# Item preparation and weight folding moved in a graph-and-experts kernel, h kept in PSUM, results scattered into the output

### What is the reference?

```python
def gnn(x, src, dst, edge_weight, edge_attr, ...):      # x is layer-normed before
    x_norm = layernorm(x, ln_g, ln_b)
    q, k, v = x_norm @ Wq.T + bq, x_norm @ Wk.T + bk, x_norm @ Wv.T + bv
    dk, dv = silu(edge_attr @ Wdk.T + bdk), silu(edge_attr @ Wdv.T + bdv)
    attn = silu(sum(q[dst] * k[src] * dk, axis=1)) * cosine_cutoff(edge_weight)
    agg = segment_sum(v[src] * dv * attn[:, None], dst, num_segments=x.shape[0])
    return x + agg @ Wo.T + bo

def ffn(xt, ...):                                       # 8 experts, the best 2 for each row
    top_p, top_idx = top_k(softmax(xt @ Wr + br), 2)
    weights = top_p / top_p.sum(-1, keepdims=True)
    xe = normalised(xt)[None] * ln_g[:, None] + ln_b[:, None]
    h = gelu(einsum('end,edh->enh', xe, W1) + b1)       # 256 -> 1024
    y = einsum('enh,ehd->end', h, W2) + b2              # 1024 -> 256
    return (weights[:, :, None] * y_of_the_two).sum(1)

x = x + gnn(layernorm(x), src, dst, ...)
x = x + ffn(layernorm(x), ...)
```

### Which lines change?

First stage: the weights are loaded ahead of the rows, and folded before the first statistics; the per-tile ranges are spread over the partitions by TensorE products into `proj` instead of a DRAM round trip; the bias products follow those. A chunk's item numbers are kept in a second tile (`tab_kept`), so that only the copy to the store's tile waits for the last store, three tiles later; its stores are issued in two parts. `agg` is cleared by ScalarE in seven pieces instead of by GpSimd. Edge stage: three slots of `kv_in` are used for its weights, now the last three instead of the first. Expert stage: `xe` and `h` are written to and read from PSUM in place, tags are copied later in a group, and the sums go straight into `out`, with the rows of empty slots left out by a bounds check.

```diff
                 for k in range(7):
-                    sp.dma_start(xt[:, k * G:(k + 1) * G, :], x_rows[:, k * G:(k + 1) * G, :]).then_inc(s_x[k], 16)
                 sp.dma_start(wqkv[:, :, :], a["wqkv_t"].rearrange("(c p) n -> p c n", p=P)).then_inc(s_w, 16)
...
+                for k in range(7):
+                    sp.dma_start(xt[:, k * G:(k + 1) * G, :], x_rows[:, k * G:(k + 1) * G, :]).then_inc(s_x[k], 16)
...
                 def between(c, u):
-                    if u == 4 and not (isinstance(c, int) and c == 0):
-                        store_chunk(c - 1)
+                    if not (isinstance(c, int) and c == 0):
+                        if u == 3:
+                            store_tiles(c - 1)
+                        elif u == 4:
+                            store_metas(c - 1)
...
-                pool.wait_ge(s_res, 16 * NT)
-                pool.memset(agg, 0.0).then_inc(s_const, 1)
...
             def _(act):
-                act.wait_ge(s_blocks, 1)
-                for k in range(2):
-                        act.dma_start(range_rows[k].rearrange("(c p) -> p c", p=P), block_f[:, k, :]) \
-                            .then_inc(s_rng_st, 16)
-                act.wait_ge(s_rng_st, 32)
-                act.dma_start(ranges[:, :, :], range_rows[:, 0:ET].unsqueeze(0).to_broadcast([P, 2, ET])) \
-                    .then_inc(s_rng, 16)
...
                 store_res(NT - 1)
+                act.wait_ge(s_res, 16 * NT)
+                act.sem_inc(gate, 1)
+                for k in range(7):
+                    act.activation(agg[:, k * G * D:(k + 1) * G * D], ones[:, 0:1].to_broadcast([P, G * D]), ACT.Copy,
+                                   scale=0.0).then_inc(agg_blank, 1)
                 act.wait_ge(s_count, 1)
                 with act.Fori(CH_IN, more_chunks(act)) as k:
                     turn_weights(k)
...
                 tile_ranges()
+                fold_weights()
                 for k in range(7):
+                    if k == 1:
+                        block_ranges()
+                    elif k == 4:
+                        item_counts()
                     dve.wait_ge(s_x[k], 16)
...
-                    if k == 4:
-                        block_ranges()
-                    elif k == 5:
-                        item_counts()
...
-                def keep_tiles(k):
+                def keep_tiles(link):
+                    link(dve.tensor_copy(tab_kept[:, :], tab_i[:, :]))
+
+                def give_tiles(k):
                     dve.wait_ge(chunk_stored, 64 * k + 64)
-                    dve.tensor_copy(tab_out[:, :], tab_i[:, :])
-                    dve.tensor_copy(rel_b[0:CH, :], metas[0:CH, 1, :]).then_inc(metas_made, 1)
+                    dve.tensor_copy(tab_out[:, :], tab_kept[:, :])
+                    dve.tensor_copy(rel_b[0:CH, :], metas[0:CH, 1, :]).then_inc(tiles_given, 1)
...
                     if u == 0:
                         if begun:
-                            keep_tiles(k - 1)
+                            keep_tiles(link)
...
                     elif u == 3 and begun:
+                        give_tiles(k - 1)
                         cut_off(k - 1, link)
...
+                for k in range(2):
+                    for i in range(FULL + 1):
+                        mm = pe.matmul(proj[:, k, i * P:(i + 1) * P], block_f[:, k, i:i + 1].to_broadcast([P, P]),
+                                       ident[:, :], start=True, stop=True)
+                    mm.then_inc(s_rng, 1)
+                pe.wait_ge(s_meets, 1)
+                bias_products()
...
-            w_in = kv_in[:, 0, :]
-            b_in = kv_in[:, 1, :]
-            b_hi = kv_in[:, 2, :]
+            w_in = kv_in[:, U - 1, :]
+            b_in = kv_in[:, U - 2, :]
+            b_hi = kv_in[:, U - 3, :]
...
-                            pool.indirect_dma_start(acc, bass.IndirectOffsetOnAxis(ap=row_i[:, k:k + 1], axis=0),
-                                                    weighed[:, k, :], None, compute_op=ALU.add) \
+                            pool.indirect_dma_start(out, bass.IndirectOffsetOnAxis(ap=row_i[:, k:k + 1], axis=0),
+                                                    weighed[:, k, :], None, bounds_check=NT * P - 1,
+                                                    oob_is_err=False, compute_op=ALU.add) \
...
-                for k in range(7):
-                    rows = slice(k * (NT // 7) * P, (k + 1) * (NT // 7) * P)
-                    sp.dma_start(out[rows, :], acc[rows, :]).then_inc(out_stored, 16)
-                sp.wait_ge(out_stored, 16 * 7)
...
-                            act.activation(h[:, j, :], h_ps[:, j, :], ACT.Gelu,
+                            act.activation(h_ps[:, j, :], h_ps[:, j, :], ACT.Gelu,
...
-                        act.activation(h_hi[:, 2 * b:2 * b + 2, :], h[:, 2 * b:2 * b + 2, :], ACT.Copy) \
+                        act.activation(h_hi[:, 2 * b:2 * b + 2, :], h_ps[:, 2 * b:2 * b + 2, :], ACT.Copy) \
...
-                        dve.tensor_scalar(xe[:, c, :], xt_ps[:, c, :], gains[:, ds(e * DC + c, 1)],
+                        dve.tensor_scalar(xt_ps[:, c, :], xt_ps[:, c, :], gains[:, ds(e * DC + c, 1)],
...
-                    dve.tensor_tensor(x_lo[:, :, :], xe[:, :, :], x_hi[:, :, :].bitcast(F32), ALU.subtract) \
+                    dve.tensor_tensor(x_lo[:, :, :], xt_ps[:, :, :], x_hi[:, :, :].bitcast(F32), ALU.subtract) \
...
                             norm_x(g + 1, following)
-                            take_tags()
...
-                        dve.tensor_tensor(h_lo[:, 2 * b:2 * b + 2, :], h[:, 2 * b:2 * b + 2, :],
+                        dve.tensor_tensor(h_lo[:, 2 * b:2 * b + 2, :], h_ps[:, 2 * b:2 * b + 2, :],
...
                     split_x(g + 1)
+                    take_tags()
```

More of the change, by code:

```diff
@@ L148, in build_program @@
         res_table = dram("res_table", [NT * P, D])
-        range_rows = dram("range_rows", [2, (FULL + 1) * P])
         meta_cols = dram("meta_cols", [MAX_ITEMS // U, P, 3 * U])
@@ L153, in build_program @@
         slot_x = dram("slot_x", [(SGS + 2) * G256, XW])
-        acc = dram("acc", [NT * P + 2 * P, D])
         in_use = []
@@ L173, in build_program @@
         iota_part = outer("iota_part", [P, 1])
+        neg_part = outer("neg_part", [P, 1])
         ones = outer("ones", [P, P])
@@ L192, in build_program @@
             dst_rows = first("dst_rows", [P, FULL + 1, P], I32)
-            ranges = first("ranges", [P, 2, ET])
             meets = first("meets", [P, ET])
@@ L283, in build_program @@
             tab_i = sb("tab_i", [P, 2], I32)
+            tab_kept = sb("tab_kept", [P, 2], I32)
             tab_out = sb("tab_out", [P, 2], I32)
@@ L325, in build_program @@
             s_blocks = sem("s_blocks")
-            s_rng_st = sem("s_rng_st")
+            s_meets = sem("s_meets")
             s_rng = sem("s_rng")
@@ L332, in build_program @@
             s_link = sem("s_link")
+            agg_blank = sem("agg_blank")
             tiles_known = sem("tiles_known")
@@ L339, in build_program @@
             meta_copied = sem("meta_copied")
+            tiles_given = sem("tiles_given")
             chunk_stored = sem("chunk_stored")
@@ L367, in store, with store_tiles @@
                     sp.dma_start(kv_table[ds(t * P, P), :], kv_out[:, s, :]).then_inc(kv_stored[s], 16)
[L369 to L372, removed]
+                def store_tiles(k):
+                    sp.wait_ge(tiles_given, k + 1)
                     sp.dma_start(rel_rows[ds(k * CH, CH), :], rel_b[0:CH, :]).then_inc(chunk_stored, 16)
@@ L377, in store_chunk, with store_metas @@
                                 .then_inc(chunk_stored, 16)
+                def store_metas(k):
+                    sp.wait_ge(meta_copied, k + 1)
+                    sp.dma_start(meta_cols[ds(k * HALVES_CH, HALVES_CH)].rearrange("h p m -> p h m"),
+                                 meta_out[:, :, :, :].rearrange("p h k u -> p h (k u)")).then_inc(chunk_stored, 16)
                 def between(c, u):
-                    if u == 4 and not (isinstance(c, int) and c == 0):
-                        store_chunk(c - 1)
+                    if not (isinstance(c, int) and c == 0):
[3 more added lines that the diff above has]
+                            store_metas(c - 1)
                 over_tiles_and_chunks(sp, store, between)
@@ L386, in _ @@
                 with sp.Fori(CH_IN, chunks) as k:
-                    store_chunk(k)
+                    store_tiles(k)
+                    store_metas(k)
                 sp.wait_ge(kv_stored[0], 16 * (NT // 2 + 1))
@@ L402, in _ @@
                             allow_small_or_imprecise_dtypes=True))
+                pool.tensor_scalar(neg_part[:, :], iota_part[:, :], -1.0, None, ALU.mult).then_inc(s_iota, 1)
                 pool.iota(iota_row[:, :], pattern=[[1, ET]], base=0, channel_multiplier=0,
@@ L434, in _ @@
                     gather_chunk(k)
-                pool.wait_ge(s_res, 16 * NT)
```

(81 more changed lines are left out.)

### What does the profiler show before the change?

How to read it: one execution, slowest core, us unless ns; L and a number is a source line. 1 busy time by engine, 2 the same in 40 slices (tenths; PEclk the granted TensorE clock), 3 DMA queues, 4 the chain that set the end, 5 groups by cost and what they waited for, 6 DMA issues and landing times. The chain is left out here.

```text
span 2627.8 us, 62050 instructions
## 1 busy us (share of the span) xinstructions
PE 2157.3 (82%) x13532; PEld 1690.8 (64%) x13533; DVE 1923.0 (73%) x5485; ACT 1392.8 (53%) x2628; POOL 1478.9 (56%) x1509
## 2 busy tenths in 40 slices
PE   0766289999999999999999997750089999999895
PEld 0555166666666666666666665650089999899895
DVE  6555389999999999999999996552046566656653
ACT  0444067777777777776777762332244544454452
POOL 0333377777778877787878875007714345424421
PEclk9878699999999999999999998755589999999897
DMA  4346277777777777777777873327222333333234
GB/s 128 93 103 103 58 218 229 225 231 224 228 233 228 229 229 230 227 234 225 232 227 233 232 209 104 161 115 257 104 70 42 77 74 71 62 58 73 33 49 126
DMA packets 286563, 412.92 MB, mean 157 GB/s; under 512 B 75931, under 2 KB 214825, under 8 KB 286294
## 3 DMA queue, kind: packets, MB, share of 16 engines
q0 software_dynamic: 93120, 268.16, 36.6%
q1 hardware_dynamic: 184262, 137.22, 18.8%
q10 hardware_dynamic: 9152, 7.23, 1.3%
HBM read 341.05 MB, written 77.82 MB: 159 GB/s over the span
## 5 line engine op out<-in xcount | busy, mean ns | idle before, releaser
L942 POOL DMA_INDIRECT kv_in<-kv_table,src_i x864 | 822.2, 952 | 256.3 <-issue 240.0
L1084 DVE TENSOR_TENSOR kv_in<-kv_in,dkv 128x1024 f32<-128x1024 f32 x432 | 525.7, 1217 | 13.2 <-ACT dkv L984 13.0
L1048 PE MATMUL agg_ps<-kv_in,onehot 128*128 128x256 f32 x1728 | 476.2, 398 | 11.0 <-DVE agg L1125 8.5
L984 ACT ACTIVATE dkv<-dkv 128x1024 f32<-128x1024 f32 x432 | 435.1, 1007 | 81.9 <-PE dkv L1022 76.2
L1644 POOL DMA_INDIRECT acc<-weighed,row_i x106 | 167.8, 1583 | 426.5 <-DVEq L1826 398.6
L1048 PEld LDWEIGHTS agg_ps<-kv_in,onehot 128*128 128x128 f32 x1728 | 293.4, 189 | 82.8 <-issue 42.1
L1752 ACT ACTIVATE h<-h_ps,b_cols 128x256 f32<-128x256 f32 x424 | 176.0, 466 | 313.9 <-PE h_ps L1704 313.6
L1112 DVE CUSTOM_DVE_ANT_0 kv_in<-kv_in,q_ps 128x256 f32<-128x256 f32 x864 | 325.6, 413 | 5.1 <-PE q_ps L1038 4.6
L1037 PE MATMUL q_ps<-q_hi,onehot_t 128*128 x864 | 269.6, 334 | 15.0 <-issue 8.5
L1037 PEld LDWEIGHTS q_ps<-q_hi,onehot_t 128*128 128x128 f32 x864 | 162.6, 188 | 175.2 <-issue 175.2
L1102 DVE TENSOR_SCALAR onehot<-iota_free,meta_in,factor 128x128 f32<-128x128 f32 x864 | 269.8, 372 | 0.2
(11 more groups left out here) (255 smaller groups left out, 4687.4 us busy)
## 6 DMA issues: line engine op xcount, KB each, us to landing
rel_in<-rel_rows SPq DMA_DIRECT2D x216, 128.0 KB
ea_in<-in_edge_attr_t SPq DMA_DIRECT2D x864, 32.0 KB
slot_x<-zero SPq DMA_DIRECT2D x16, 952.0 KB, 15.2
xs<-slot_x SPq DMA_DIRECT2D x55, 272.0 KB, 3.1
kv_in<-kv_table,src_i POOLq DMA_INDIRECT x864
kv_table<-kv_out SPq DMA_DIRECT2D x49, 256.0 KB
w_raw<-in_w POOLq DMA_DIRECT2D x12, 1024.0 KB
agg<-in_x SPq DMA_DIRECT2D x7, 896.0 KB, 16.0
```

What stands on the lines that cost most here:

```text
L942: pool.indirect_dma_start(kv_in[:, u, :], None, kv_table, bass.IndirectOffsetOnAxis(ap=src_i[:, h, u:u + 1], axis=0)) \
L984: act.activation(dkv[:, p % 3, :, :], dkv[:, p % 3, :, :], ACT.Silu).then_inc(dkv_silu[p % 3], 1)
L1048: mm = pe.matmul(agg_ps[:, 0:D], onehot[:, p % 3, k, :], kv_in[:, 2 * p + k, D:2 * D], start=(k == 0), stop=(k == 1))
L1084: dve.tensor_tensor(kv, kv, dkv[:, p % 3, :, :], ALU.mult).then_inc(kv_made[p % 3], 1)
```

### How long did it take before?

| what | before |
|---|---|
| median of 3 runs | 2620.28 us (2618.70 to 2627.96) |
| the profiled execution | 2629.49 us, its span 2627.8 us |
| busy in the span: PE, DVE, ACT, POOL | 2157.3, 1923.0, 1392.8, 1478.9 us |
| VectorE's scales (L573) start; TensorE's bias products (L721) start | 63.38 us; 64.01 us |
| last wide evacuation of the projection (L602) starts | 283.05 us |
| first instructions of the edge stage | 317.46 us |
| PE idle before L1717 (second layer), for h_lo | 28.9 us |
| PE idle before L1704 (first layer), for x_lo | 7.1 us |
| mean of one: h_lo (L1810), Gelu (L1752), h_hi (L1756) | 834, 466, 632 ns |

### What did the forecast say?

The prediction took each of three places to be bound by something else and summed them apart: 18 + 40 + 7 + 1 + 22 + 22 = 110 us, so 2620 - 110 = 2510 us, between 2488 and 2540 in 8 of 10 cases.

### What happened to the run time?

The edit saved 2.8% of the run time.

| what | before | after |
|---|---|---|
| median | 2624.12 us (4 runs; 3 of them are those of the table above) | 2547.53 us (4 runs, 2544.47 to 2556.23) |
| ratio to before | 1 | 0.9716, 95% interval 0.9695 to 0.9736 |
| the profiled execution, its span | 2629.49 us, 2627.8 us | 2546.28 us, 2544.3 us |

What follows compares the result with a forecast made beforehand.

Steps and rivals of the forecast that it cites:

- the sum of 110 us: Whole kernel: savings of 18 + 40 + 7 + 1 + 22 + 22 us, taken from 2620 to give 2510 us.
- The bounds of the range: Whole kernel: low takes 50 us saved in projection, 32 in experts; high takes half of both; stated as 2488 and 2540.
- The projection: First stage: VectorE's 38.2 us wait for item stores moves half a chunk later, where the store has landed; 40 us saved.
- The edge stage: After the projection: begins perhaps 1 us earlier, ordered by SyncE's issues; 0 us forecast for the stage itself.
- The start: Front: folding in early gaps and ranges from TensorE bring the first transpose from 77.05 to about 59 us; 18 saved.
- the clearing of agg with an earlier edge stage: Projection's end: clearing on ScalarE fits into the wait for gathers, 7 us saved; edge stage begins perhaps 1 us earlier.
- the tail: Kernel's end: scattering into the output removes the copy from acc, begun at 2605.35 of 2627.8 us; 22 us saved.
- The experts: Expert stage: with h and xe in PSUM, most of TensorE's 36 us waiting for h_lo and x_lo goes; 22 us saved.
- The way to slower that I had named: Experts: ScalarE's Gelu and rounding pay more in PSUM, 2 us in each of 53 groups; 2678 us; slower 0.02.

### Why was the prediction wrong in its size?

**The main cause of the measured time.** The change saved 76.6 us (2624.1 to 2547.5 us; 83.5 us between the profiled spans) in five places: 20.5 us at the start, 23.0 in the projection, 7.8 between projection and edge stage, 20.0 in the experts and 20.5 at the tail, less 8.1 in the edge stage. No one of them carries it. The direction and four of the five sizes were forecast within 3 us; the sum of 110 us was too large by the projection (17 us) and the edge stage (8). The bounds of the range come to 2490 and 2541 us by their own terms, not 2488 and 2540; 2547.5 lies outside both.

**The projection: 40 us forecast, 23 saved. This step failed.** The kernel stores a chunk's item numbers between the tiles, and VectorE waited 38.2 us for these stores. I moved the wait to where the store has landed, took all of it as saved, with a little more for TensorE's clock, and put what the stores do to others at nothing. They still cost. The 240 pieces of 4 bytes that a chunk writes are now issued one tile earlier, right ahead of the fifth tile's k and v store, and in the trace the DMA engines move 13 to 16 GB/s for some 6 us. With two slots for k and v, VectorE stood still at the chunk's first tile until a slot was free, 20.1 us in all, a wait that the kernel before did not have. The slow stretch itself was not new: the kernel before moved 46 to 49 GB/s there, but VectorE was then standing still for the item stores. Two runs show that this wait kept the projection from its gain. With three slots the wait was 3.9 us, the projection took 156.9 us from first to last evacuation instead of 177 to 184, and the kernel 2525.2 us (ratio 0.9610 against 0.9716). With the 4-byte stores alone put behind the last tile the wait was 0.9 us, that stretch 157.3 us and the kernel 2530.6 us (0.9642). Putting the 144-byte stores behind it instead left the wait at 22.7 us and the stretch at 185.6 us, so pieces of 144 bytes are not the cause. With either cure the projection would have saved the 40 us forecast, and a little more: 199.7 us before, 157 after. The profile before had the sign: a store of half a KB in 4-byte pieces landed 8.6 us after its issue, one of 180 KB after 4.3.

The Trainium skill's page "DMA: Bandwidth & Descriptors", under "Why small descriptors are slow (HBM only)", gives fixed costs for each packet and each descriptor. The trace agrees that small pieces cost far more than their bytes (8.6 us for half a KB); but those costs would put 1280 pieces of 144 bytes above 240 of 4, and here taking out the 4-byte ones mattered and taking out the others did not. By the size of the effect the measurement goes beyond the page. Why these stores cost so much no run here shows: two stores of larger pieces in their place, which would part the size of the pieces from the number of stores in the queue, were not tried.

**Where the wait stood was only part of it.** With VectorE's wait put back in its old place, and the stores as changed, it came to 6.3 us and not 38.2, and the projection took 190.9 us from first to last evacuation, 7 to 14 more than with the wait moved; the kernel took 2560.5 us, ratio 0.9743 against 0.9716, with intervals that overlap. That the earlier issue of the 4-byte stores had shortened the wait already is argued from the order of the stores.

**The edge stage: nothing forecast, 8.1 us lost. Open.** Its code in the loop is unchanged. In the one profile of before it took 1448.7 us, in the nine profiles of kernels with the change 1451.8 to 1457.4. It is not lost at the start: counted from the stage's first instruction, the first of 432 sums into `agg` comes 0.5 us later than before, the 201st 2.7 us and the last 8.9 us, so it is spread over the loop. Part may be the one execution of before. What else differs there, the places of its tiles in SBUF and of its tables in memory, was not tried apart.

**The start (18, measured 20.5), the clearing of agg with an earlier edge stage (7 + 1, measured 7.8) and the tail (22, measured 20.5) came as forecast.** VectorE took the folding into its early gaps, and the first transpose came at 56.5 us instead of 77.05. The VectorE step that GpSimd's memset of `agg` had stretched to 7.52 us took 0.23. With the sums going into the output the copy at the end is gone. These rest on the two traces; no run undid one of them alone.

**The experts: 22 forecast, 20.0 measured, by another road.** I expected most of TensorE's 36 us of waiting for h_lo and x_lo (the low parts that VectorE splits off the activations) to go. They went to 20.2 us, but a wait of 8.8 us for rows came with the later copy of the tags, so 29.0 were left. That 22 was forecast and 20.0 measured is in part luck. h_lo beside a split was no longer slow (mean 834 to 691 ns over all), but the weighing, whose operands lie in SBUF, went from 367 to 592 ns, and in VectorE's order it stands ahead of the next group's h_lo. The other 13 us are TensorE's busy time, 644.7 to 631.5 us for the same 5300 matmuls, at a granted clock of 0.96 before and 0.99 after. Its longest wait for h_lo was 5.1 us before and 3.0 after. With the tags copied early it was 4.5 us, at 0.97, though the waits were then the fewest (7, against 14 after and 19 before), so in these profiles the clock went with the length of the waits and not with their number. The way to slower that I had named, ScalarE paying more for h in PSUM, did not come: the Gelu took 446 ns there against 466 in SBUF, the rounding 598 against 632. With h and xe alone back in SBUF the kernel took 2593.1 us (stage 716.4 us instead of 676.2), so the placement is worth 40 us in the changed order of the work. The later copy of the tags is right with h in PSUM: with it early again the stage took 684.4 us, against 672.2 to 677.6 in seven profiles with it late. That with h in SBUF the later copy costs some 20 us is argued from 716.4 against 696.2 us (the 716.7 us of the kernel before, less the 20.5 saved at the tail), and was not run.

The Trainium skill's page "SBUF — State Buffer", under "SBUF: two separate sides", says that VectorE and GpSimd take a shared pair of ports under an exclusive lock for a whole instruction. The traces agree: x_lo with a PSUM operand takes 0.68 us beside a GpSimd subtraction of 4.60 us, the tag copy within SBUF 3.71 us beside the same one.

### What carries over to other kernels?

A wait that is taken away gives back only the time until the next thing that the same stores delay: look at the DMA engines' GB/s behind it, and for the slots whose stores stand behind the small ones in the queue. Write tables of single numbers seldom, in large pieces or late, or give the large stores one slot more. The sign is in the list of DMA issues: few KB and a late landing. If a helper engine holds up SBUF reads, moving one operand to PSUM frees that instruction, and the hold-up then lands on the next SBUF-only instruction in the order; look at what stands behind it.

### What did the runs show of the hardware?

- Two stores of 120 pieces of 4 bytes each were followed by some 6 us in which the DMA engines moved near 15 GB/s; without them, and with 1280 pieces of 144 bytes still written, the same place in the chunk showed 67 to 201 GB/s. The time does not show at the 4-byte packets (9 ns each as a rule) but at those behind them: packets of 144 bytes took up to 5.7 us each, and with the 144-byte stores away packets of 2048 bytes up to 4.9 us. I had taken the larger number of pieces, and the larger number of bytes, to be the costlier.
- A memset of `agg` on GpSimd, which reads nothing, stretched a VectorE instruction within SBUF from 0.23 to 7.52 us; the same clearing on ScalarE, 11.21 us long, ended as that instruction began, so the two were not side by side. VectorE's 128x1 instructions beside this clearing took 0.14 to 0.16 us, as they do elsewhere in the projection.
- Scattering with a sum straight into the output with a bounds check took 1556 ns for one instruction on GpSimd, against 1583 into the table before.
